# First nodes, root and messages of a graph convolution placed beside the last chunk of the attention pass

### Which function is being tuned?

```python
# layer 0: attention, per graph
feats = einsum('bnf,hfo->bhno', h, kernel)
f_self, f_other = h @ attention_kernel, h @ attention_kernel_2
masked = a * einsum('hbnd,hbdm->hbnm', f_self, f_other)
masked = where(masked >= 0, masked, 0.2 * masked) / sqrt(16) + where(a == 0, -1e9, 0)
attn = softmax(masked, axis=-1) * (a != 0)
x = layernorm(x + relu(attn @ feats + bias))
# layer 1: three graph convolutions
def conv(X, A, Wm, Ws, b): return A @ (X @ Wm.T) + X @ Ws.T + b
H = relu(conv(x, adj, Wm0, Ws0, b0)); H = relu(conv(H, adj, Wm1, Ws1, b1)); H = conv(H, adj, Wm2, Ws2, b2)
x = layernorm(x + H)
```

### Which lines change?

It changes the place and the order of work, not what is computed. The turning of the first two groups of nodes and the first two sets of messages of a graph go from behind pass B into its steps 263 to 275, through the bank `misc`; the square root for the first five chunks, its inverse and the scaling of their nodes go to steps 259 to 263, and the centring of these chunks begins at step 216. In the first layer the slots of groups 0 and 1 that need only the first two sets of messages (48 of 72 each) come first, then the rest of both, then group 2. The third nodes and messages, the values' projection, the later messages and the turning back stand at fixed slots; the next graph's pass A units begin at slot 60 with two units every 6.5 slots, where they began at 24 with two every 7. The queries' projections begin at step 224 and stand 6 steps apart. The last chunk's result is turned at slot 3, and the load of the turned x waits for the load of FO.

```diff
--- before.py
+++ after.py
@@ -71,14 +71,16 @@
 SLOTS = 3 * T
 GROUP = T // GROUPS
 HALF = T // 2
-A_FROM = 24
-A_EVERY = 7
+A_FROM = 60
 LAST_A = ALL + 5
 DRAIN = ALL + 11
-QK_FROM = 232
-QK_EVERY = 8
-RELOAD = (242, 250, 258, 266, 274)
-VALUES_AT = (40, 60, 80)
+QK_FROM = 224
+QK_EVERY = 6
+RELOAD = (232, 238, 244, 250, 256)
+VALUES_AT = (100, 112, 124)
+NODES_AT = 44
+MESSAGES_AT = {52: (0, 2), 154: (1, 0), 168: (1, 1), 226: (1, 2), 298: (2, 0), 370: (2, 1), 442: (2, 2)}
+BACK_AT = {514: 0, 586: 1}
 
 
 def half_a(s):
@@ -260,8 +262,16 @@
 
         def units_g(at):
 
-            n, r = divmod(at - A_FROM, A_EVERY)
-            return (2 * n, 2 * n + 1) if r == 0 and 0 <= n < AHEAD // 2 else ()
+            n = (2 * (at - A_FROM) + 12) // 13
+            return (2 * n, 2 * n + 1) if 0 <= n < AHEAD // 2 and at == A_FROM + 13 * n // 2 else ()
+
+        def slots(l):
+
+            if l > 0:
+                return [(j, s) for j in range(GROUPS) for s in range(SLOTS)]
+            two = 2 * 3 * GROUP
+            return ([(j, s) for j in range(2) for s in range(two)] + [(j, s) for j in range(2) for s in range(two, SLOTS)]
+                    + [(2, s) for s in range(SLOTS)])
 
         def apart(eng):
 
@@ -404,6 +414,8 @@
                     load_others(b + 1)
                     sp.wait_ge(pv_done, (b + 1) * (NC * T))
                     apart(sp)
+                    sp.wait_ge(fo_in, (b + 2) * 96)
+                    apart(sp)
                     sp.dma_start(xTv, xt[b + 1]).then_inc(xv_in, 16)
                     load_queries(b + 1, NC - 1)
                     for n in range(AHEAD):
@@ -544,20 +556,31 @@
                     values_b(b, (s - 5) // 2)
                 if a == 1 and n % TILE_UNITS == 3:
                     turn_shift(b, n // TILE_UNITS - 1)
-                if s % UNITS == 5 and s >= UNITS:
+                if s % UNITS == 5 and UNITS <= s < ALL:
                     turn_result(b, s // UNITS - 1)
+                if s == 263 or s == 265:
+                    turn_nodes(b, (s - 263) // 2, misc)
+                if s == 267 or s == 271:
+                    messages(b, 0, (s - 267) // 4, misc)
                 c, r = projected(s)
                 if b + 1 < B and r == 0:
                     project((b + 1) * NC + c)
 
-            def messages(b, l, j):
+            def messages(b, l, j, bank):
 
                 n = b * (LAYERS * GROUPS) + l * GROUPS + j
+                if bank is misc:
+                    take_misc(m3_rest, n + 1)
+                elif l == 0:
+                    pe.wait_ge(ot_done, (b + 1) * NC)
+                if b == 0 and n == 0:
+                    pe.wait_ge(g_loaded, 16 * 2 * (3 * LAYERS))
+                    apart(pe)
                 pe.wait_ge(ht_done, b * (GROUPS * (LAYERS + 1)) + l * GROUPS + j + 1)
                 pe.wait_ge(m3_rest, n)
                 apart(pe)
                 for i in range(CT):
-                    last = mm(pM[0:P, 128 * i:128 * i + 128], HT[:, C * j + P * i:C * j + P * i + P],
+                    last = mm(bank[0:P, 128 * i:128 * i + 128], HT[:, C * j + P * i:C * j + P * i + P],
                               WD[:, LAYERS + l, :], start=True, stop=True)
                 last.then_inc(mp_full, 1)
 
@@ -574,34 +597,28 @@
                                                ident[:, :])
                 last.then_inc(yt_full, 1)
 
-            def between(b, l, j, s):
-
-                at = (l * GROUPS + j) * SLOTS + s
+            def between(b, at):
+
                 if b + 1 < B and at in VALUES_AT:
                     project_values(b + 1, VALUES_AT.index(at))
-                if l == 0 and j == 0:
-                    if s == 2:
-                        messages(b, 0, 1)
-                    if s == 24:
-                        turn_nodes(b, 2)
-                    if s == 36:
-                        messages(b, 0, 2)
-                if j >= 1 and s == 10:
-                    if l + 1 < LAYERS:
-                        messages(b, l + 1, j - 1)
-                    else:
-                        turn_back(b, j - 1)
-                if j == 0 and l >= 1 and s == 10:
-                    messages(b, l, GROUPS - 1)
+                if at == 3:
+                    turn_result(b, NC - 1)
+                if at == NODES_AT:
+                    turn_nodes(b, 2, pB[:, 1, 0, :])
+                if at in MESSAGES_AT:
+                    messages(b, *MESSAGES_AT[at], pM)
+                if at in BACK_AT:
+                    turn_back(b, BACK_AT[at])
                 if b + 1 < B:
                     for n in units_g(at):
                         step_a(b + 1, n)
 
-            def turn_nodes(b, j):
-
+            def turn_nodes(b, j, bank):
+
+                if bank is misc:
+                    take_misc(ht_done, b * (GROUPS * (LAYERS + 1)) + j + 1)
                 pe.wait_ge(x1_done, b * (GROUPS + 1) + (j + 1 if j < 2 else GROUPS + 1))
                 apart(pe)
-                bank = (pA[:, 0, :], pA[:, 1, :], pB[:, 1, 0, :])[j]
                 for i in range(CT):
                     last = nc.tensor.transpose(bank[:, P * i:P * i + P],
                                                X[:, (CT * j + i) * 2 * F:(CT * j + i + 1) * 2 * F], id_p)
@@ -609,36 +626,29 @@
 
             def convolutions(b):
 
-                if b == 0:
-                    pe.wait_ge(g_loaded, 16 * 2 * (3 * LAYERS))
-                    apart(pe)
                 pe.wait_ge(at_done, (b + 1) * (NC * PIECES))
                 apart(pe)
-                turn_nodes(b, 0)
-                turn_nodes(b, 1)
-                pe.wait_ge(result_placed, (b + 1) * NC)
-                apart(pe)
-                messages(b, 0, 0)
                 for l in range(LAYERS):
-                    for j in range(GROUPS):
+                    for at, (j, s) in enumerate(slots(l)):
+                        between(b, l * GROUPS * SLOTS + at)
                         bank = pAcc[:, (l * GROUPS + j) % 2, :]
-                        pe.wait_ge(ht_done, b * (GROUPS * (LAYERS + 1)) + l * GROUPS + j + (2 if l or j == 2 else 1))
-                        apart(pe)
-                        for s in range(SLOTS):
-                            between(b, l, j, s)
...
-                        last.then_inc(acc_full, 1)
+                        if s == 0:
+                            pe.wait_ge(ht_done, b * (GROUPS * (LAYERS + 1)) + l * GROUPS + j + (2 if l or j == 2 else 1))
+                            apart(pe)
+                        t, a = s // 3, s % 3
+                        if j == 0 and s % (3 * GROUP) == 0:
+                            pe.wait_ge(m3_done, b * (LAYERS * GROUPS) + l * GROUPS + t // GROUP + 1)
+                            apart(pe)
+                        tile = t // 2 + HALF * (t % 2)
+                        for h in range(2):
+                            last = mm(bank[F * h:F * h + F, 0:C], M3[:, l % 2, t, a, :],
+                                      AT[:, tile, N // 2 * h + C * j:N // 2 * h + C * j + C].bitcast(FP8),
+                                      start=(s == 0), stop=(s == SLOTS - 1), skip_group_check=True)
+                        if s == 0:
+                            mm(bank[:, 0:C], WD[:, l, :], HT[:, C * j:C * j + C], start=False, stop=False,
+                               skip_group_check=True)
+                        if s == SLOTS - 1:
+                            last.then_inc(acc_full, 1)
                 turn_back(b, GROUPS - 1)
...
@@ -779,9 +789,17 @@
                     apart(dve)
                 if s >= UNITS and 6 <= s % UNITS < 11:
                     finish_step(b, s // UNITS - 1, s % UNITS - 6)
-                i = s - (ALL - UNITS + 1)
-                if 0 <= i < 7 * (NC - 1):
+                i = s - 216
+                if 0 <= i < 7 * (NC - 2):
                     center_nodes(b, i // 7, i % 7)
+                if 0 <= s - 251 < 7:
+                    center_nodes(b, NC - 2, s - 251)
+                if s == 260:
+                    invert_std(b, 0)
+                if 0 <= s - 261 < GROUPS:
+                    scale_nodes(b, s - 261, s - 261 < GROUPS - 1)
+                if 0 <= s - 269 < 7 and s != 272:
+                    split_messages(b, 0, (s - 269) // 4, (s - 269) % 4, misc)
 
             def layernorm_step(i, xq, q, n, m, sem, other, squares, dst, order, done):
...
@@ -867,37 +885,36 @@
...
-            def split_messages(b, l, j):
+            def split_messages(b, l, j, i, bank):
 
                 n = b * (LAYERS * GROUPS) + l * GROUPS + j + 1
                 high, mid, low = (M3[:, l % 2, GROUP * j:GROUP * j + GROUP, a, :] for a in range(3))
                 left = REST.rearrange("p (t f) -> p t f", f=F)
...
-
-            def between(b, l, j, s):
-
...
+                if i == 0:
+                    if n > 1:
+                        dve.wait_ge(m3_done, n - 1)
+                    dve.wait_ge(m3_high, n)
```

(77 more changed lines are left out.)

### What does the profiler show before the change?

How to read it: one execution, slowest core, us unless ns; L and a number is a source line. 1 busy time by engine, 2 the same in 40 slices (tenths; PEclk the granted TensorE clock), 3 DMA queues, 4 the chain that set the end, 5 groups by cost and what they waited for, 6 DMA issues and landing times.

```text
span 6752.6 us, 98908 instructions
## 1 busy us (share of the span) xinstructions
PE 6394.9 (95%) x35760; PEld 2496.7 (37%) x35760; DVE 5963.8 (88%) x10517; ACT 2767.9 (41%) x5206; POOL 1963.2 (29%) x1879
## 2 busy tenths in 40 slices
PE   5899999999999999999999999999999999999999
PEld 1233343333433334333343334433344333433334
DVE  5999889998899978999889997899978999789981
ACT  0066601665026650366404663056620566116660
POOL 1233312333123321333213332133411334123320
PEclk9999999999999999999999999999999999999999
DMA  4333433334233342333423334243332444334310
GB/s 107 106 107 108 106 88 100 106 105 113 79 102 109 102 107 81 106 109 100 107 82 107 109 107 97 84 112 107 110 90 84 112 110 112 84 91 112 103 54 6
DMA packets 278021, 661.87 MB, mean 98 GB/s; under 512 B 90331, under 2 KB 129947, under 8 KB 277019
## 3 DMA queue, kind: packets, MB, share of 16 engines
q1 hardware_dynamic: 277530, 655.55, 36.3%
HBM read 630.81 MB, written 24.58 MB: 97 GB/s over the span
## 4 chain that ended last, share of the span: by engine, by line
DVE 49%; PE 45%; issue 4%; ACT 2%; DMA 1%; SPq 0%; DVEq 0%; POOL 0%; ACTq 0%; POOLq 0%
DVE pB L730 15%; PE pB L635 13%; DVE misc L690 10%; DVE pA L730 8%; PE pO L530 6%; PE pA L462 5%; DVE pA L680 4%; PE pB L462 4%; PE pB L506 3%; PE pB L518 3%; DVE pB L680 3%; PE misc L472 2%; DVE cm L690 2%; PE pA L518 2%; PE pA L506 2%
## 5 line engine op out<-in xcount | busy, mean ns | idle before, releaser
L970 ACT ACTIVATE E<-pB 125x500 f32<-125x500 f32 x3072 | 1632.4, 586 | 915.6 <-PE pB L518 889.8
L730 DVE SCALAR_TENSOR_TENSOR pB<-pB,MT 125x1000 f32<-125x1000 f32 x1536 | 1885.8, 1230 | 77.7 <-PE pB L506 76.3
L635 PE MATMUL pB<-AT,M3S 125*64 125x500 fp8e4 x10368 | 1251.6, 380 | 37.7 <-DVE M3S L883 37.6
L1110 POOL TENSOR_SCALAR MT<-AT 125x1000 bf16<-125x1000 f32 x576 | 593.3, 1030 | 2285.3 <-issue 2106.7
L690 DVE CUSTOM_DVE_ANT_0 misc<-misc,M 125x500 f32<-125x500 f32 x1728 | 1171.4, 678 | 65.5 <-PE misc L472 65.2
L530 PE MATMUL pO<-E,VA 125*17 125x500 f32 x9216 | 1195.2, 591 | 4.1 <-ACT E L970 4.0
L1100 POOL TENSOR_SCALAR M<-A 125x1000 bf16<-125x1000 f32 x576 | 603.1, 1047 | 2037.6 <-DVE cm L680 1425.9
L680 DVE CUSTOM_DVE_ANT_0 pA<-pA,M 125x1000 f32<-125x1000 f32 x720 | 869.2, 1207 | 312.9 <-PE pA L462 299.1
L970 ACT ACTIVATE E<-pA 125x500 f32<-125x500 f32 x1536 | 819.1, 586 | 534.5 <-PE pA L518 527.3
L518 PE MATMUL pB<-FQ,FO 98*125 98x500 bf16 x3072 | 971.9, 398 | 27.0 <-DVE pB L730 26.7
L730 DVE SCALAR_TENSOR_TENSOR pA<-pA,MT 125x1000 f32<-125x1000 f32 x768 | 946.0, 1232 | 44.8 <-PE pA L506 42.8
(11 more groups left out here) (88 smaller groups left out, 3749.6 us busy)
## 6 DMA issues: line engine op xcount, KB each, us to landing
A<-in_adj SPq DMA_DIRECT2D x576, 437.5 KB
AT<-in_adj_turned SPq DMA_DIRECT2D x576, 437.5 KB
A<-in_adj SPq DMA_DIRECT2D x576, 50.8 KB
AT<-in_adj_turned SPq DMA_DIRECT2D x576, 50.8 KB
scratch<-M3S SPq DMA_DIRECT2D x48, 375.0 KB, 4.1
FS<-scratch SPq DMA_DIRECT2D x288, 62.5 KB, 3.0
FO<-scratch SPq DMA_DIRECT2D x48, 375.0 KB, 12.6
E<-in_x_turned SPq DMA_DIRECT2D x8, 750.0 KB, 23.0
```

The lines of the kernel that those rows point to most:

```text
L635: last = mm(bank[F * h:F * h + F, 0:C], M3[:, l % 2, t, a, :], AT[:, tile, N // 2 * h + C * j:N // 2 * h + C * j + C].bitcast(FP8), start= ...
L730: v.scalar_tensor_tensor(out=pu, in0=pu, scalar=0.0, op0=ALU.max, in1=MT[:, e % RING, s // PAIRS % 2, :].unsqueeze(1).broadcast_to([P, 2, C]),
L970: nc.scalar.activation(E[0:P, s % 4, C * a:C * a + C], bank_b(s)[0:P, a, 0:C], ACT.Exp, scale=0.2).then_inc(exp_done, 1)
L1110: g.tensor_scalar(MT[:, e % RING, :, :], AT32[:, e % 2, :, :], -1.0, BIG, ALU.add, ALU.mult).then_inc(mt_ready, 1)
```

### How fast was the old version?

| | us |
|---|---|
| time, median of 3 executions | 6755.26 (6752.68 to 6756.08) |
| the profiled execution: time, span | 6754.39, 6752.6 |
| TensorE (PE) busy | 6394.9 (95%) |
| VectorE (DVE) busy | 5963.8 (88%) |
| ScalarE (ACT) busy | 2767.9 (41%) |
| GpSimd (POOL) busy | 1963.2 (29%) |
| mean granted clock of TensorE | 0.987 |

### What did the forecast say?

TensorE was taken to bound the kernel through most of the changed stretch, except at the turn. Net 12.9 - 7.8 = 5.1 us a graph, times 8 is 41 us, or 6714; with overlap 6710 us, range 6675 to 6745.

### Did it help?

The kernel now needs 0.73% more time.

The changed kernel takes 6805.14 us (median of four, 6795.56 to 6816.06) against 6755.67 us: a ratio of 1.0073 with a 95% interval of 1.0057 to 1.0089, so it is slower by about 50 us. The profiled execution is the slowest of the four: 6816.06 us with a mean granted clock of 0.986. The other three took 6808, 6802 and 6796 us at 0.987, 0.989 and 0.990: the longer an execution, the lower its granted clock. Against the profile before, its span is 61.7 us longer.

A forecast was written before the change was run, and what follows sets the result against it.

The forecast's parts named there:

- The convolution starts right behind the values: At the turn after pass B: of 13.9 us between the last values' matmuls and the convolution's run, about 2.2 stay, 11.7 go.
- That is worth 12.9 us a graph: At the turn between pass B and convolution: 11.7 us of gap saved plus about 1.2 us of clock, a graph.
- Denser units cost no waits: Among the convolution's slots: units every 6.5 slots for 7 fill the earlier start; possible VectorE waits were left at nothing.
- The clock would stay up: In the 10 us after the turn: the clock staying at full gives about 1.2 us more a graph.
- 7.8 us a graph come back in pass B: In pass B, beside steps with little room: moved work costs 3.4 us on TensorE, 2 on VectorE, 2.4 of ScalarE stall.
- The stall that the root's two table loads put on TensorE: Amid pass B's exponents: square root's and exponent's tables at 1.28 us each, banks three deep, 2.4 us of stall a graph.
- The 2 us forecast for VectorE's scaling and splitting: In pass B: scaling and six splitting operations of up to 0.69 us, 2 us counted as excess over VectorE's room.
- The nodes and messages: In pass B: two turns of nodes (1.2 us) and two sets of messages (about 1.1 each) cost TensorE 3.4 us.
- The strongest way to the other side: In pass B: the shared bank's serial chain stalls exponents 15 us a graph instead of 7.8, giving 6772 us; slower 0.11.

### Why was the prediction wrong?

Some words first. A unit is one product of the next graph's pass A, whose bank TensorE fills and VectorE reads; 180 units of the next graph stand, in pairs, between the slots (pairs of fp8 matmuls) of a graph's convolutions. The last graph has none. FO is the operand that the units read. A relu is VectorE's operation in each of the 288 steps of pass B. The root is the square root of the layernorm that the change put at step 259.

Predicted were 6710 us, 41 to 45 us less than before, and measured were 6805 us, 50 us more. The main cause: the prediction took the convolution's earlier start as a gain of 12.9 us a graph, and where another graph follows, the stretch from pass B's last relu to the next graph's first became 4.3 us longer instead (304.2 to 308.5 us). The first unit could not start earlier, because the load of FO had not landed, and from there on TensorE's waits rose from 8.9 to 18.9 us, nearly all of them for VectorE to give a bank back (6.7 and 17.7 us). So nothing was left to pay for the 5.1 us a graph by which pass B grew. Over the whole execution the forecast was a gain of 103 us in this stretch against 62 in pass B; measured were 19 and 42 us, both losses. The step that failed is the one that counted the earlier start in full for every graph and put the denser units' waits at nothing. Point by point:

- **The convolution starts right behind the values: right.** Counted from pass B's last relu it starts after 4.3 us instead of 13.2. The wait of 4.7 us for the messages is gone.
- **That is worth 12.9 us a graph: right only where no units follow, and nearly so.** The last graph's end shrank from 191.6 to 180.3 us, by 11.3: 5.4 us of TensorE's busy time (168.40 to 163.01 us; 2.0 of them because its work there no longer falls on half clock, the rest work that moved to pass B) and 5.9 us of its waits. In the other seven graphs this was more than taken back.
- **Denser units cost no waits: wrong.** The first unit reads FO, which is loaded again once pass B has read it for the last time; its loads take up to 20.5 us to land. So the first unit's maximum comes 24.4 us behind the last relu, as it did before (24.6), and TensorE now waits 0.8 to 2.8 us ahead of this unit. It fills the time up to it with 60 slots of the convolution instead of 24, and only 588 are left for 90 pairs of units: 6.5 slots a pair for 7. These lines tell of TensorE's waits in one graph before and after (who is waited for: us in total, times, longest):

```profile
PE pB L462 <- DVE cm L680: 4.4, 10, 0.6
PE pA L462 <- DVE cm L680: 2.3, 5, 0.9
```

```profile
PE pB L474 <- DVE cm L690: 11.2, 34, 0.6
PE pA L474 <- DVE cm L690: 6.6, 8, 1.9
```

- One such wait in the changed kernel. Six slots (12 matmuls) end, the first unit of the pair goes in at once, and the second waits for VectorE to be through with its bank:

```profile
2530.29 1.46 PE L644 MATMUL pB<-AT,M3S 125*64 125x500 fp8e4 x12
2531.21 0.14 DVE L690 DVE_READ_ACCUMULATOR2_ANT cm<- 125x1 f32 x1
2531.21 1.24 DVE L690 CUSTOM_DVE_ANT_0 pB<-pB,M 125x1000 f32<-125x1000 f32 x1
...
2531.68 0.64 PE L474 MATMUL pA<-FO,FS 96*125 96x500 bf16 x2
2532.37 0.14 DVE L690 DVE_READ_ACCUMULATOR2_ANT cm<- 125x1 f32 x1
...
2532.57 0.64 PE L474 MATMUL pB<-FO,FS 96*125 96x500 bf16 x2 [0.25 <-DVE cm L690]
2533.13 1.67 PE L644 MATMUL pB<-AT,M3S 125*64 125x500 fp8e4 x14
```

- Such waits follow the length of the gap between two pairs. Of the changed kernel's gaps of six slots with no other matmuls in them (36 a graph) 82% end in a wait of the second unit, of its gaps of seven such slots (25) 12%, and of the nine gaps of six slots that also hold other matmuls none. Before the change, with seven slots everywhere, it was 12% too. Waits of 0.20 to 0.35 us at second units sum to 6.2 us a graph, where before they summed to 0.6. Waits of the pair's first unit, the long ones near the messages, went from 2.3 to 6.7 us; why those grew was not isolated. With 7 slots a pair (two altered forms of the changed kernel) the waits were 11.0 and 11.6 us, and with 6 slots 18.6 us. So they don't rise further from 6.5 to 6 slots: there 35 of 57 plain gaps end in a wait.
- **What the head start was worth and where it went.** From the first unit's maximum to the next graph's first relu, 279.6 us before were 269.7 of TensorE's work (counted at full clock), 9.2 of waits and 0.7 that its work lost at half clock. After, 284.0 us were 261.1, 19.3 and 3.7. The 36 slots and the nodes and messages that moved ahead saved 8.6 us; waits took 10.0 and the clock 3.0. The waits and the clock hang together: the longest wait, 1.94 us, stands at the same pair in all seven graphs, and each time half clock of 3.4 or 6.8 us begins at it or within some 2 us behind its end. By arithmetic the new waits are 70 us in seven graphs, more than the 62 us by which the span grew, so the sign hangs on them; by the same arithmetic the forecast of 41 us would have been missed without them too. No run took them away at no price: with the units one by one in the changed kernel the waits fell to 5.6 us, TensorE's work grew by 13.7 us, and the kernel took 6801 us.
- **The load of FO was not in the prediction at all.** With the units put back to slot 24 and every 7 slots, TensorE stood still for 12 us at the first of them, and the kernel took 6823 us. With the same order and only a sixth of that load's bytes from the second graph on, the first unit's maximum came at 12.7 us, the turn and convolutions took 296.3 us, 7.9 less than before the change, and the kernel took 6730 us. So the mechanism of the forecast works once the load is out of its way, with 7.9 us of the forecast 12.9.
- **The clock would stay up: only at the turn.** The windows at the turn are at full clock now, but half-clock stretches came up elsewhere, behind the waits at the units and behind the root in pass B: 173 us of them in the whole execution before, 191 after. In the stretch of turn and convolutions the share not granted is 4.1 us before and 3.9 after, so the 1.2 us a graph forecast from it did not come.
- **7.8 us a graph come back in pass B: right in kind, high in size, and its parts fit by luck where they fit.** It was 5.1 us (513.8 to 518.9). The stall that the root's two table loads put on TensorE was forecast at 2.4 us; steps 259 to 265 took 12.4 us for 9.7 (medians). TensorE's wait for ScalarE there is 1.62 us; in the one graph where no half clock followed it the steps took 11.0 us, so about half of the 2.7 is the stall and half the clock, which the forecast had not. With the root left out the kernel took 6777 us for 6805, and pass B 515.0 us. The 2 us forecast for VectorE's scaling and splitting are not found at their steps; steps 216 to 259, with the next graph's projections and the centring drawn together, which the prediction did not price, took 73.9 us for 71.8. The nodes and messages, which the prediction had at 3.4 us of TensorE's work, cost nothing at their steps: 17.3 us for steps 265 to 275 in both. Their work went into idle time there.
- **The strongest way to the other side** was given as a stall of 15 us a graph from the chain through the one shared bank. That is not what happened: those steps took 17.3 us before and after, and pass B grew by 5.1 us in all.

The Trainium skill (ScalarE: Activation LUTs, What ACT_TABLE_LOAD costs) puts a switch to another table set at about 1.28 us for the load and 1.38 us for a drain, 2.66 us in all. The trace agrees on the load (1.28 us, twice), but from the end of the last exponent ahead of the root (2454.99) to the next one's start (2457.82) there are 2.83 us with both loads and the root's 0.22 in them, so no drain of that length is seen here, and the measurement decides.

What remains open: of the 15.6 us between the last graph's -11.3 and the others' +4.3, 10.0 are waits at the units, up to 1.5 the new wait ahead of the first one, and 2.4 TensorE's work at half clock, which fell from 2.0 us to none in the last graph's end and rose from 3.4 to 3.8 us in the others. The kernel with the root left out fits that: its convolutions have the same code, and their stretch was 2.4 us shorter with 2.7 us less clock loss. The last 1.7 us were not traced.

### What carries over to other kernels?

Before a wait is counted as a gain, look for the next thing in that queue which can't move with it: here a load that starts at a fixed point and lands 20 us later fixed the first unit's time, and the idle time at the turn only changed its place. Work that fills the gaps while another engine empties a bank is a stock: what is spent early is missing later, so ask of each gap whether it still covers the partner's time for one bank. Count a stall's clock with it: here stalls of 1.6 to 1.9 us were followed by half clock. And price a function of another table between two exponents by two table loads on ScalarE and by how deep the banks behind it are, even where the function itself takes 0.2 us.

### What did the runs show of the hardware?

- A change of kind between two matmuls costs TensorE time that no wait shows: a matmul of 96 rows in bf16 begins 0.31 us after a fp8 one of 64 columns of weights, where the next fp8 one begins after 0.098 us on average. With the units one by one, and so with 175 such changes a graph for 88, the turn and convolutions held 300 us of busy time for 287 with the same matmuls in pairs.
- Standing still for 12 us in front of the first unit came with 13.7 us of granted clock at half in all seven graphs; in one of them it fell 3.2 us into the stall and came back 4.8 us behind it.
- Short stalls did it too. The wait of 1.6 to 1.9 us for the table loads in pass B was followed by half clock of 3.4 to 10.2 us in seven of eight graphs, the wait of 1.94 us among the units by 3.4 or 6.8 us in all seven. At the first unit, where TensorE had slots to run up to it, waits of 0.8 to 1.5 us brought no drop in five graphs, and waits of 1.8 and 2.8 us came with 3.4 and 6.8 us of half clock in two.
- Four executions of the same changed kernel spread over 20 us, in step with their mean granted clock (0.986 to 0.990). The kernel before spread over 5 us.
